# Keeping the residual stream in the output tensor and adding the last norm to it with accumulating transfers

**Profile.** The page is one execution under the profiler, slowest core; times in us unless marked ns, Lnnn a source line. Parts: engine busy times, 40 slices in busy tenths (PEclk is TensorE's granted clock), DMA queues, the critical chain, the costliest instruction groups (busy, mean ns, idle before and its releaser), DMA issues.

```text
span 4291.2 us, 71975 instructions; the slowest of 8 cores (4284.7 to 4291.2 us)
## 1 busy us (share of the span) xinstructions
PE 4099.0 (96%) x26651; PEld 2529.3 (59%) x26885; DVE 2578.1 (60%) x4954; ACT 897.6 (21%) x1433; POOL 4.4 (0%) x11
## 2 busy tenths in 40 slices
PE   5999998899999999999999999999989999999995
PEld 3888873444444444444444444444478888888884
DVE  7788776596555555555554554554475555866654
ACT  8666653471010010000011001011000000010101
POOL 0000000000000000000000000000000000000000
PEclk7999999999999999999999999999999999999998
DMA  6444443363444444444444444444475556888867
GB/s 208 148 141 146 142 152 106 120 239 124 139 144 139 139 144 133 140 143 136 142 141 133 140 143 139 139 143 135 140 241 174 174 174 193 273 235 234 232 177 264
DMA packets 229121, 702.44 MB, mean 164 GB/s; under 512 B 20262, under 2 KB 39846, under 8 KB 220198
## 3 DMA queue, kind: packets, MB, share of 16 engines
q1 hardware_dynamic: 196204, 658.30, 49.7%
q10 hardware_dynamic: 32576, 39.53, 2.6%
HBM read 633.79 MB, written 63.96 MB: 163 GB/s over the span
## 4 chain that ended last, share of the span: by engine, by line
PE 85%; DVE 6%; issue 3%; ACT 3%; DMA 2%; DVEq 0%; ACTq 0%; SPq 0%; POOL 0%; POOLq 0%
PE bank L571 28%; PE bank L615 24%; PE bank L543 7%; PE bank L554 7%; PE bank L548 7%; PE bank L359 5%; PE bank L510 3%; DVE csum L743 1%; DVE csum L741 1%; DMA draw<-dn_s 1%; PE bank L328 1%; PE bank L442 1%; DMA hw<-qk_s 1%; PE bank L578 1%; PE bank L619 1%
## 5 line engine op out<-in xcount | busy, mean ns | idle before, releaser
L571 PE MATMUL bank<-xln,usb 128*128 128x512 bf16 x5389 | 1193.9, 379 | 9.0 <-issue 2.2
L571 PEld LDWEIGHTS bank<-xln,usb 128*128 128x128 bf16 x5504 | 535.1, 98 | 650.7 <-issue 11.5
L615 PE MATMUL bank<-og,dsum 128*128 128x256 bf16 x5504 | 666.3, 273 | 2.5 <-DVE ebuf L1116 1.8
L615 PEld LDWEIGHTS bank<-og,dsum 128*128 128x128 bf16 x5504 | 534.2, 98 | 72.8 <-issue 3.0
L615 PE MATMUL bank<-og,draw 128*128 128x256 bf16 x4128 | 517.6, 274 | 21.1 <-DVE og L987 11.4
L615 PEld LDWEIGHTS bank<-og,draw 128*128 128x128 bf16 x4128 | 398.1, 98 | 77.3 <-issue 23.9
L1086 DVE TENSOR_TENSOR usb<-rawb 128x512 bf16<-128x512 bf16 x344 | 145.6, 423 | 482.0 <-DMA rawb<-gu_s 277.8
L359 PE MATMUL bank<-vt,csum 128*128 128x256 bf16 x3072 | 351.4, 273 | 17.7 <-DVE csum L743 17.7
L997 DVE TENSOR_TENSOR dsum<-draw 128x512 bf16<-128x512 bf16 (+1 forms) x352 | 146.7, 417 | 340.6 <-DMA draw<-dn_s 319.9
L359 PEld LDWEIGHTS bank<-vt,csum 128*128 128x128 bf16 x3072 | 295.9, 98 | 66.4 <-issue 31.1
L543 PE MATMUL bank<-sx,rawa 128*128 128x512 bf16 x1347 | 319.4, 379 | 4.8 <-issue 4.5
(11 more groups left out here) (164 smaller groups left out, 3880.3 us busy)
## 6 DMA issues: line engine op xcount, KB each, us to landing
draw<-dn_s SPq DMA_DIRECT2D x320, 512.0 KB, 4.6
rawb<-gu_s SPq DMA_DIRECT2D x258, 512.0 KB, 3.6
rawa<-gu_s SPq DMA_DIRECT2D x172, 512.0 KB, 5.5
craw<-conv_s SPq DMA_DIRECT2D x96, 768.0 KB, 5.2
rawb<-gu_s SPq DMA_DIRECT2D x86, 544.0 KB, 4.9
hid_d<-hstage ACTq DMA_DIRECT2D x43, 512.0 KB, 2.8
og<-hid_d SPq DMA_DIRECT2D x20, 1024.0 KB, 8.2
xw<-xs SPq DMA_DIRECT2D x18, 1024.0 KB, 8.1
```

Of the source, the lines that this page charges most:

```text
L571: m = pe.matmul(bank[:, :], u2(n, quad)[:, k * 128:(k + 1) * 128], rhs[:, 4 * i + k, :], start=(i == 0 and k == 0), stop=False)
L615: i = pe.matmul(bank, weights[:, w0 + c * 128:w0 + (c + 1) * 128], x[:, c, slot, :], start=(start and first and c == 0), stop=(stop and la ...
```

**Timings so far.**

| what | us |
|---|---|
| time, median of 3 (range) | 4296.83 (4291.98 to 4702.51) |
| profiled execution, its time | 4292.76 |
| span of its slowest core (spans of all: 4284.7 to 4291.2) | 4291.2 |
| PE busy, share of the span | 4099.0, 96% |
| DVE busy, share | 2578.1, 60% |
| ACT busy, share | 897.6, 21% |

**Reference program.**

```python
x = x + layernorm(attn(layernorm(x)))     # convolution of 3 taps, block attention, projection
x = x + layernorm(ffn(layernorm(x)))      # hidden size 11008

def layernorm(x, eps=1e-5):
    m = mean(x); v = var(x)
    return (x - m) / sqrt(v + eps)

def ffn(x):                               # lora: a rank-16 addition to each product
    hidden = silu(lora(x, gate_w)) * lora(x, up_w)
    return lora(hidden, down_w)
```

**Patch.** The attention part stores x in `out_d` in place of `x2_d`, which is gone, and x is not loaded again. Each piece of tile 0 is one ScalarE operation, scale times y plus shift, in f32, and an accumulating transfer adds it to `out_d`. In the tail ScalarE does this for columns 0 to 2047 of each group and VectorE for columns 2048 to 4095, each followed by an accumulating transfer. These transfers are issued by GpSimd, one after another. The load of y for the tail stands before the last two weight loads in SyncE's program, where it stood behind them.

```diff
-    x2_d = nc.dram_tensor("x2_d", [NT * TT, D], F32).ap()
...
     def v_tail(ve):
         ve.wait_ge(FT, 16)
         for g in range(4):
-            for h in range(2):
-                c = slice(h * 2048, (h + 1) * 2048)
-                ve.wait_ge(S["j_x"], N_PIECE + 2 * g + h + 1)
-                ve.scalar_tensor_tensor(xt[g][:, c], ft[:, g, c], jst[g][:, 100:101], xt[g][:, c],
-                                        op0=ALU.mult, op1=ALU.add).then_inc(S["j_res"], 1)
+            ve.wait_ge(S["j_sh"], 4 + g + 1)
+            ve.tensor_scalar(xt[g][:, 2048:4096], ft[:, g, 2048:4096], jst[g][:, 100:101], jst[g][:, 102:103],
+                             op0=ALU.mult, op1=ALU.add).then_inc(S["j_res"], 1)
...
-    def s_piece_shift(sc, m):
-        sc.wait_ge(XP[m % 2], 32 * (m // 2 + 1))
+    def s_piece(sc, m):
+        sc.wait_ge(XP[m % 2], 16 * (m // 2 + 1))
         sc.wait_ge(S["j_sh"], m // 8 + 1)
-        sc.activation(px[m % 2][:, :], px[m % 2][:, :], AF.Identity,
-                      bias=jst[m // 8][:, 102:103]).then_inc(S["j_x"], 1)
...
+        if m >= 2:
+            sc.wait_ge(OS[m % 2], 16 * (m // 2))
+        sc.activation(px[m % 2][:, :], py[m % 2][:, :], AF.Identity, bias=jst[m // 8][:, 102:103],
+                      scale=jst[m // 8][:, 100:101]).then_inc(S["j_x"], 1)
...
+        sc.wait_ge(FT, 16)
         for g in range(4):
-            for h in range(2):
-                c = slice(h * 2048, (h + 1) * 2048)
-                if h == 0:
-                    sc.wait_ge(XH[g], 80)
-                    sc.wait_ge(S["j_sh"], 4 + g + 1)
-                sc.activation(xt[g][:, c], xt[g][:, c], AF.Identity, bias=jst[g][:, 102:103]).then_inc(S["j_x"], 1)
+            sc.wait_ge(S["j_sh"], 4 + g + 1)
+            sc.activation(xt[g][:, 0:2048], ft[:, g, 0:2048], AF.Identity, bias=jst[g][:, 102:103],
+                          scale=jst[g][:, 100:101]).then_inc(S["j_x"], 1)
...
         if m >= 2:
-            sy.wait_ge(OS[m % 2], 16 * (m // 2))
-        sy.dma_start(px[m % 2][:, :], x2_d[g * 128:(g + 1) * 128, c:c + PCOL]).then_inc(XP[m % 2], 16)
+            sy.wait_ge(S["j_x"], m - 1)
         sy.dma_start(py[m % 2][:, :], ffn_d[g * 128:(g + 1) * 128, c:c + PCOL]).then_inc(XP[m % 2], 16)
-
-    def y_tail_x(sy, g):
-        sy.wait_ge(S["dstep"], LAST_USE[1][(16384 * (g + 1) - 1) // 14336] + 1)
-        sy.dma_start(xt[g][:, :], x2_d[TT + g * 128:TT + (g + 1) * 128, :]).then_inc(XH[g], 16)
...
-            for g in range(4):
-                if r == min(LAST_USE[1][(16384 * (g + 1) - 1) // 14336] + 5, N_RING - 1):
-                    y_tail_x(sy, g)
-        y_tail_f(sy)
-        for g in range(4):
-            for h in range(2):
-                sy.wait_ge(S["j_res"], N_PIECE + 2 * g + h + 1)
-                sy.dma_start(out_d[TT + g * 128:TT + (g + 1) * 128, h * 2048:(h + 1) * 2048],
-                             xt[g][:, h * 2048:(h + 1) * 2048]).then_inc(OS[h], 16)
+            if r == N_RING - 3:
+                y_tail_f(sy)
...
     def gpsimd_prog(gp):
...
+        for i in range(4):
+            gp.wait_ge(X2[i], 64)
+        for m in range(N_PIECE):
+            g, c = m // 8, m % 8 * PCOL
+            gp.wait_ge(S["j_x"], m + 1)
+            gp.dma_start(out_d[g * 128:(g + 1) * 128, c:c + PCOL], px[m % 2][:, :],
+                         accum_op=ALU.add).then_inc(OS[m % 2], 16)
+        for g in range(4):
+            gp.wait_ge(S["j_res"], g + 1)
+            gp.dma_start(out_d[TT + g * 128:TT + (g + 1) * 128, 2048:4096], xt[g][:, 2048:4096],
+                         accum_op=ALU.add).then_inc(OS[1], 16)
+            gp.wait_ge(S["j_x"], N_PIECE + g + 1)
+            gp.dma_start(out_d[TT + g * 128:TT + (g + 1) * 128, 0:2048], xt[g][:, 0:2048],
+                         accum_op=ALU.add).then_inc(OS[0], 16)
```

More of the change, by code:

```diff
@@ L1056, in v_last_scales @@
                              op=ALU.add).then_inc(S["j_sh"], 1)
-    def v_piece(ve, m):
-        ve.wait_ge(S["j_x"], m + 1)
-        ve.scalar_tensor_tensor(px[m % 2][:, :], py[m % 2][:, :], jst[m // 8][:, 100:101], px[m % 2][:, :],
-                                op0=ALU.mult, op1=ALU.add).then_inc(S["j_res"], 1)
     def v_tail(ve):
@@ L1175, in v_down @@
                 v_last_scales(ve, 0)
-            for m in range(N_PIECE):
-                if r == PIECE_STEP[m] + 5:
-                    v_piece(ve, m)
         v_down_unit(ve, NT * DU - 1)
@@ L1433, in s_down @@
             for m in range(N_PIECE):
-                if r == PIECE_STEP[m] + 2:
-                    s_piece_shift(sc, m)
+                if r == PIECE_STEP[m] + 3:
+                    s_piece(sc, m)
             for n in range(NT * DU):
@@ L1444, in s_down @@
                 s_last_sqrt(sc, 0)
-            for m in range(N_PIECE):
-                if r == PIECE_STEP[m] + 4:
-                    s_piece_store(sc, m)
         s_down_rows(sc, NT * DU - 1)
         s_last_sqrt(sc, 1)
+        sc.wait_ge(FT, 16)
         for g in range(4):
-            for h in range(2):
-                c = slice(h * 2048, (h + 1) * 2048)
-                if h == 0:
-                    sc.wait_ge(XH[g], 80)
-                    sc.wait_ge(S["j_sh"], 4 + g + 1)
-                sc.activation(xt[g][:, c], xt[g][:, c], AF.Identity, bias=jst[g][:, 102:103]).then_inc(S["j_x"], 1)
+            sc.wait_ge(S["j_sh"], 4 + g + 1)
+            sc.activation(xt[g][:, 0:2048], ft[:, g, 0:2048], AF.Identity, bias=jst[g][:, 102:103],
+                          scale=jst[g][:, 100:101]).then_inc(S["j_x"], 1)
     def scalar_prog(sc):
@@ L1534, in y_piece @@
         if m == 0:
-            for i in range(4):
-                sy.wait_ge(X2[i], 64)
             sy.wait_ge(FS[0], 16 * (DU // 2))
@@ L1594, in sync_prog @@
                 sy.wait_ge(S["f_add"], i + 1)
-                sy.dma_start(x2_d[b * 128:(b + 1) * 128, h * 2048:(h + 1) * 2048],
+                sy.dma_start(out_d[b * 128:(b + 1) * 128, h * 2048:(h + 1) * 2048],
                              xh(i)[:, :]).then_inc(X2[i % 4], 16)
```

**Forecast.** It took the engine time as bound by the tail's transfers, which have nothing to hide behind. Its sum was 4295 - 11 (loads of x) + 3 (load of y) + 15 (tail) = 4302 us, range 4280 to 4335.

**Effect.** New time over old: 1.0054, so slower.

The changed kernel takes 4316.92 to 4317.81 us, 1.0054 times the time of the kernel before [1.0037, 1.0071]: about 23 us slower. In some executions of every kernel here the cores of one die ran at a lower granted clock than the others, in three of the six of this one (which lifts their median to 4391.42 us), so times are those of the other executions, and rows are of cores on an undisturbed die, here core 5 (its span: 4312.4 us; the same core before: 4289.5 us).

The account below looks back on a forecast made before the run.

Parts of the forecast that it names:

- the tail: Last norm of tile 1: each byte stored is also read and added; likeliest about 46 us instead of 28.9.
- half of 400 GB/s: Tail transfers: if reading and adding halves the rate, 8 MB take about 42 us.
- 15 us of loss: The tail's term in the sum for the likeliest case, +15 us.
- the 17 of its own text: Tail at half the rate: about 46 us instead of 28.9, 17 us lost.
- case of a quarter of the rate: Much slower accumulating transfers: about 4340 us, and they could delay weights in the pieces too.
- if the rate stayed: Tail with accumulating transfers at the unchanged rate of stores: 3 us won.
- The removed loads of x: Last 90 us: four loads, 8 MB on the weights' queue, make TensorE wait twice; removal worth about 11 us.
- The load of y put ahead of the last two weight loads: Before the tail: 9 or 10 us of load against 12 us, weights land behind it; new wait of about 3 us.
- The pieces: Tile 0: TensorE busy without a gap, DMA share 0.80, transfers cost about the old load and store; no effect expected.

**Why the prediction was right in direction and range, and where it missed.**

The prediction was 4302 us with a range of 4280 to 4335, and 0.96 for a change within 2%. The kernel took 4317 us, 23 us more than before: inside the range, slower as forecast, and within 2%. Two of its terms were too small, and both errors went the same way. The range was wide enough for both.

**The main cause of the slowdown is the tail, and it was mis-sized.** The last norm of tile 1 sends 8.39 MB to the output after all other work is done, with nothing to hide behind. An accumulating transfer takes as long there as a load and a store of its bytes together. The tail, from the first operation of the norm to the end, took 28.5 to 29.3 us before and 56.5 to 57.8 us after, 28 us more. With plain stores in place of the accumulating ones, on the same GpSimd queue, it took 27.6 to 29.3 us and the kernel 4288 to 4291 us. With those plain stores and as many bytes of plain loads beside them it was back at 55.3 to 56.3 us, and the kernel at 4316 us.

The prediction had the mechanism (each byte is also read), but took the rate as half of 400 GB/s, which gave 42 us of transfer and a tail of 46 us. The transfers took 50.0 to 51.8 us, at 154 to 163 GB/s of output in the middle. Plain stores alone ran at 367 GB/s rather than 400, and loads and stores together moved only 321 to 348. Another 3 us without a byte stood at the end. Its sum then carried 15 us of loss, even less than the 17 of its own text. Its case of a quarter of the rate is also too low: by its own terms it adds up to about 4346 us, not 4340, and both lie outside its range.

**The work saved on the engines bought nothing.** VectorE's operation on 128x2048 fell from about 2.3 us (18.19 for eight) to 1.3 (5.11 for four), and both engines were done 8 us after the scales were ready, against 20.3 before. The prediction gave 3 us for this if the rate stayed. With plain stores it did stay, at 367 GB/s, and the tail was no more than 1 us shorter than before: its bytes started 2 us earlier, but the end came 2.5 to 3 us behind the last byte in place of 1.0 to 1.5. The 8.39 MB set the tail before as well.

**The removed loads of x were worth what was forecast.** Forecast 11 us. From the end of the third last unit to that of the unit before the last it took 68.9 to 71.7 us before and 59.0 us after, 10 to 13 us less. After, TensorE was busy for 25 of the 25 us from 4200 on core 5, where it had been busy for 17.9.

**The load of y put ahead of the last two weight loads cost more than the 3 us forecast.** From the end of the unit before the last to the end of the last it took 13.8 to 17.0 us instead of 10.1. With the load back behind the weights it took 10.1 us on four cores and 12.0 on two, and the kernel 4310 us. The prediction set 9 or 10 us of transfer against 12 us of slack. But the load took 12.8 to 15.8 us to land on cores 4 to 7, and on core 5 the weight load issued 2.5 us after it landed after 14.5 us. The wait that followed, 2.3 to 5.1 us, was near the 3 us. What was left out is the restart: on core 5, after the wait of 5.06 us, TensorE was at the lower clock level (a granted clock of 0.50 from 4236 to 4237, 1.2 in place of 2.4 GHz), and its 12 matmuls took 2.55 us in place of 1.47. After the waits of 2.3 and 3.1 us on cores 6 and 4 the same 12 took 1.47 us.

**The pieces cost nothing, as forecast.** With the pieces by accumulation and the tail as before the kernel took 4293 to 4297 us, ratio 0.999 [0.9959, 1.0022].

In sum, about 11 us gained, 4 to 7 lost by the order of the loads, and 28 lost in the tail: 21 to 24 us, against 23 measured.

Whether the DMA engines or the DRAM limits the two streams is open: the engines' share is about 1.0 in the accumulating run, the plain one and the one with two streams, and no run varied the number of cores that write at once.

**What to carry to other kernels.**

An accumulating transfer removes a load from the program, not from the machine: it reads its destination when it runs, and where only transfers are left it took as long here as a load and a store of its bytes. Beside busy compute that was free (32 pieces of 256 KB, one every 11 us), but at the end of a kernel it moves a load that could run early into the stretch where only transfers are left. Do the residual's load ahead of time there, and store plainly. The early load is not free either: here it made TensorE lose 10 to 13 us, but the accumulation cost 28. And a large load is put behind the last small ones that the matmuls wait for.

**What was not expected of the hardware.**

The trace's bytes do not show an accumulating transfer's read: the page counts 16.78 MB less read from DRAM, and the GB/s of the accumulating transfers look like those of slow engines. The DMA share beside the GB/s tells that the engines do more than is counted: 1.02 at 154 GB/s, against 1.02 at 367 for plain stores.

The kernel ended later behind its last byte when GpSimd had issued the transfers: 2.5 to 3.3 us in the changed kernel and with plain stores, against 1.0 to 1.5 us with SyncE's stores in the kernel before and in the one with accumulation in the pieces alone. No run shows what these 2 us are spent on.

GpSimd's issue of one plain 1 MB store took 1.27 us while VectorE's tensor_scalar ran and 0.53 us after that had ended, seen in the run with plain stores and not tested by itself. An accumulating one took 0.89 to 1.79 us even after VectorE had ended. All of it is hidden behind the transfers:

```profile
4253.99 5.12 DVE L1061 TENSOR_SCALAR xtail<-ftail,misc 128x2048 f32<-128x2048 bf16 x4
...
4256.70 1.27 POOL L1643 DMA_DIRECT2D out<-xtail  x1
4257.96 1.27 POOL L1641 DMA_DIRECT2D out<-xtail  x1
4259.22 0.53 POOL L1643 DMA_DIRECT2D out<-xtail  x1
```
